# A second small table looked up by one-hot products for the last two tiles, and a sixth raw buffer

## The diff under test

Two tables instead of one are late: gathered for tiles 0 and 1, looked up by one-hot products for tiles 2 and 3. The second is built on VectorE and ScalarE after the last group of tile 2, and its products follow the first layer of tile 1. Tiles 2 and 3 gather 16 tables each, grouped 4, 4, 4, 3, 1 instead of 4, 4, 4, 4, 1. There are six raw buffers instead of five. For the last tile the turn and the bias of the tile before come ahead of the first gram round, and the second layer ahead of the second gram round. The last z_hi is written in two pieces, and the first layer starts on the first of them. ScalarE issues the load of table 0 after `minus_row` instead of before it. The short warm-up has 34 products instead of 40.

```diff
--- before.py
+++ after.py
@@ -45,10 +45,10 @@
 POSITIONS = [0] + [f + 1 for f in ONE_HOT] + [f + 1 for f in GATHERED]
 FIRST_GATHERED = 1 + len(ONE_HOT)
 
-LATE_TABLE = GATHERED[-1]
+LATE_TABLES = GATHERED[-2:]
 LATE_FROM = 2
 LATE_SAMPLES = BATCH // TILES * (TILES - LATE_FROM)
-LOOKED_UP = ONE_HOT + [LATE_TABLE]
+LOOKED_UP = ONE_HOT + LATE_TABLES
 LATE = len(ONE_HOT)
 
 PER_FILL = 4
@@ -60,6 +60,8 @@
 ROUNDS = 2
 Z_CHUNKS = -(-FEATURES // CLASSES)
 
+Z_FIRST = 3
+
 W1_PIECE = 2
 W1_PIECES = -(-Z_CHUNKS // W1_PIECE)
 HALF = P // 2
@@ -67,15 +69,33 @@
 TWO_BY_SCALAR = (0, 1, 2, 3, 4, 5, 6)
 LOW_PART_AT = 4
 ALTERNATE = (7, 8)
-RAW_BUFFERS = 5
+RAW_BUFFERS = 6
 IDS_BUFFERS = 4
 WARM_UP = 24
-SHORT_WARM_UP = 40
+SHORT_WARM_UP = 34
 
 
 def group(t, k):
 
-    return [i for i in GROUPS[k] if t < LATE_FROM or GATHERED[i] != LATE_TABLE]
+    if t < LATE_FROM:
+        return list(GROUPS[k])
+    first = (0, 4, 8, 12, 15, len(GATHERED) - len(LATE_TABLES))
+    return list(range(first[k], first[k + 1]))
+
+
+def group_of(t, i):
+
+    return [k for k in range(len(GROUPS)) if i in group(t, k)][0]
+
+
+def slot(n):
+
+    return n % 2 if n < LATE else 0
+
+
+def user_before(n):
+
+    return n - 2 if n <= LATE else n - 1
 
 
 def order_of_work():
@@ -86,18 +106,21 @@
     gram = [[("gram", t, r) for r in range(ROUNDS)] for t in range(TILES)]
     last_turns = [("turn", LAST, half) for half in range(2)]
 
-    late = ("one_hot", LATE)
+    late = [("one_hot", LATE + i) for i in range(len(LATE_TABLES))]
     items = [look_ups[0], ("bottom",)]
     between = g[0] + g[1][:2]
     for n, look_up in enumerate(look_ups[1:]):
         items += [look_up] + between[n:n + 1]
 
 
-    items += [gram[0][0], bottom[0], gram[0][1]] + g[1][2:] + [layer1[0], late]
+    items += [gram[0][0], bottom[0], gram[0][1]] + g[1][2:] + [layer1[0], late[0]]
     for t in range(1, TILES):
-        items += [gram[t][0], turn[t - 1], bias[t - 1], bottom[t], gram[t][1], layer2[t - 1]]
+        if t == LAST:
+            items += [turn[t - 1], bias[t - 1], gram[t][0], bottom[t], layer2[t - 1], gram[t][1]]
+        else:
+            items += [gram[t][0], turn[t - 1], bias[t - 1], bottom[t], gram[t][1], layer2[t - 1]]
         if t == 1:
-            items += g[2] + [layer1[1]]
+            items += g[2] + [layer1[1], late[1]]
         elif t == 2:
             items += g[3][:3] + [layer1[2]] + g[3][3:]
     items += [layer1[LAST], last_turns[0], bias[LAST], last_turns[1], layer2[LAST]]
@@ -107,7 +130,7 @@
 def order_of_loads():
 
     return ([("table", n) for n in range(len(ONE_HOT))] + [("w1", i) for i in range(W1_PIECES)] +
-            [("table", LATE)])
+            [("table", LATE + i) for i in range(len(LATE_TABLES))])
 
 
 STAGES = ("layer1", "turn", "layer2", "bias", "bottom_product")
...
@@ -377,7 +401,7 @@
                 for k in range(len(GROUPS)):
                     if t >= 2:
 
-                        pool.wait_ge(filled, FILLS.index(("group", t - 2, k)) + 1)
+                        pool.wait_ge(filled, FILLS.index(("group", t - 2, group_of(t - 2, group(t, k)[-1]))) + 1)
                     for i in group(t, k):
                         f = GATHERED[i]
                         pool.indirect_dma_start(
@@ -398,15 +422,15 @@
                 dst = feat[:, :, 0].rearrange("d (p t) -> d p t", t=TILES)
             elif item[0] == "one_hot":
                 src, dst = bank[:], feat[:, :, 1 + item[1]]
-                if item[1] == LATE:
+                if item[1] >= LATE:
                     src = bank[:, 0:LATE_SAMPLES].rearrange("d (b t) -> d b t", t=TILES - LATE_FROM)
-                    dst = late(feat[:, :, FEATURES - 1])
+                    dst = late(feat[:, :, FEATURES - len(LATE_TABLES) + item[1] - LATE])
             elif item[0] == "turn":
                 empty_turn(engine, item, bank)
                 return
             else:
                 _, t, k = item
-                count, first = len(group(t, k)), FIRST_GATHERED + GROUPS[k][0]
+                count, first = len(group(t, k)), FIRST_GATHERED + group(t, k)[0]
                 src = bank[:, 0:count * P].rearrange("d (i p) -> d p i", i=count)
                 dst = feat[:, t::TILES, first:first + count]
             copy_on(engine)(dst, src).then_inc(emptied[engine], 1)
@@ -467,7 +491,7 @@
             def make_one_hot(n):
 
                 if n >= 2:
-                    dve.wait_ge(filled, looked_up(n - 2))
+                    dve.wait_ge(filled, looked_up(user_before(n)))
                 dve.wait_ge(ids_spread[n], 16)
                 for at, c in enumerate(by_vector(n)):
                     if at == LOW_PART_AT and n >= 2:
...
@@ -502,6 +526,8 @@
                         empty_fill(dve, 0, n)
                     if item[0] == "one_hot" and item[1] + 2 < len(ONE_HOT):
                         make_one_hot(item[1] + 2)
+                    if item == ("group", LATE_FROM, len(GROUPS) - 1):
+                        make_one_hot(LATE + 1)
                     for i in range(W1_PIECES):
                         if W1_AFTER[i] == n:
                             split_w1(i)
@@ -551,8 +577,8 @@
 
                 act.wait_ge(table_loaded[n], 32)
                 if n >= 2:
-                    act.wait_ge(filled, looked_up(n - 2))
-                nc.scalar.copy(table_hi[0:SPREAD, n % 2], raw("table", n)[0:SPREAD]).then_inc(table_hi_ready, 1)
+                    act.wait_ge(filled, looked_up(user_before(n)))
+                nc.scalar.copy(table_hi[0:SPREAD, slot(n)], raw("table", n)[0:SPREAD]).then_inc(table_hi_ready, 1)
 
                 act.wait_ge(ids_spread[n], 16)
                 for at, c in enumerate(by_scalar(n)):
@@ -570,9 +596,9 @@
                 act.wait_ge(w1_loaded[i], 16)
                 nc.scalar.copy(w1_part(w1_hi, i), raw("w1", i)).then_inc(w1_hi_ready, 1)
 
-            load_table(act, 0)
             act.wait_ge(row_number_ready, 1)
             nc.scalar.mul(minus_row[:], row_number[:], -1.0).then_inc(minus_row_ready, 1)
+            load_table(act, 0)
             act.wait_ge(minus_row_ready, 1)
             act.wait_ge(one_ready, 1)
             split_table(0)
@@ -584,6 +610,8 @@
                         empty_fill(act, 1, n)
                     if item[0] == "one_hot" and item[1] + 2 < len(ONE_HOT):
                         split_table(item[1] + 2)
+                    if item == ("group", LATE_FROM, len(GROUPS) - 1):
+                        split_table(LATE + 1)
                     for i in range(W1_PIECES):
                         if W1_AFTER[i] == n:
                             split_w1(i)
@@ -596,7 +624,12 @@
                     act.wait_ge(z_ready[1], ROUNDS * t + r + 1)
                     if t >= 2:
                         act.wait_ge(layer1_done, t - 1)
-                    nc.scalar.copy(round_of(z_hi[:, t % 2], r), z[:, :, :, r]).then_inc(z_hi_ready, 1)
+                    if (t, r) == (LAST, ROUNDS - 1):
+                        nc.scalar.copy(round_of(z_hi[:, t % 2], r)[:, 0:Z_FIRST], z[:, 0:Z_FIRST, :, r]).then_inc(z_hi_first_ready, 1)
+                        nc.scalar.copy(round_of(z_hi[:, t % 2], r)[:, Z_FIRST:Z_CHUNKS],
+                                       z[:, Z_FIRST:Z_CHUNKS, :, r]).then_inc(z_hi_ready, 1)
+                    else:
+                        nc.scalar.copy(round_of(z_hi[:, t % 2], r), z[:, :, :, r]).then_inc(z_hi_ready, 1)
                     if t == 0 and r == ROUNDS - 1:
                         split_table(LATE)
                 elif item[0] == "layer1":
...
@@ -703,8 +736,14 @@
                     pe.wait_ge(w1_lo_ready, W1_PIECES)
                 for bank, columns in layer1_parts(t):
                     into = bank[:, columns]
-                    pe.wait_ge(z_hi_ready, ROUNDS * (t + 1))
+                    if t == LAST:
+                        pe.wait_ge(z_hi_ready, ROUNDS * t + 1)
+                        pe.wait_ge(z_hi_first_ready, 1)
+                    else:
+                        pe.wait_ge(z_hi_ready, ROUNDS * (t + 1))
                     for g in range(Z_CHUNKS):
+                        if t == LAST and g == Z_FIRST:
+                            pe.wait_ge(z_hi_ready, ROUNDS * (t + 1))
                         nc.tensor.matmul(into, z_hi[:, t % 2, g], w1_hi[:, g, columns], start=False, stop=False)
                         nc.tensor.matmul(into, z_hi[:, t % 2, g], w1_lo[:, g, columns], start=False, stop=False)
                     pe.wait_ge(z_lo_ready, ROUNDS * (t + 1))
```

More of the change, by code:

```diff
@@ L205, in build @@
         one = sb("one", [P, 1])
-        hits = sb("hits", [P, len(LOOKED_UP), CHUNKS])
+        hits = sb("hits", [P, len(LOOKED_UP), CHUNKS - 1])
         distance = sb("distance", [P, BATCH], mybir.dt.bfloat16)
@@ L259, in build @@
         z_hi_ready = sem("z_hi_ready")
+        z_hi_first_ready = sem("z_hi_first_ready")
         z_lo_ready = sem("z_lo_ready")
@@ L302, in samples_looked_up @@
         def samples_looked_up(n):
-            return LATE_SAMPLES if n == LATE else BATCH
```

(15 more changed lines are left out.)

## What the kernel has to compute

```python
e = jnp.stack([tbl_f[ids[:, f]] for f in range(26)], axis=1)      # 26 tables of 1000 to 125000 rows x 128
all_emb = jnp.concatenate([r_bottom_output[:, None, :], e], axis=1)   # (512, 27, 128)
gram = jnp.einsum('bfd,bgd->bfg', all_emb, all_emb)
z = gram[:, _TRIU_I, _TRIU_J]                                     # 351 pairs, triu_indices(27, k=1)
h = jnp.concatenate([z, r_bottom_output], axis=1)
h = jnp.maximum(h @ W_top1 + b_top1, 0.0)                         # (479, 512)
h = jnp.maximum(h @ W_top2 + b_top2, 0.0)                         # (512, 256)
y = h @ W_top3                                                    # (256, 1)
```

## Baseline

| | before |
|---|---|
| median of 3 runs | 118.68 us (118.26 to 119.13) |
| profiled execution | 118.58 us |
| span in the profile | 116.7 us |
| granted TensorE clock | 0.998 |
| TensorE busy | 101.2 us (87%) |
| VectorE busy | 83.8 us (72%) |
| ScalarE busy | 79.1 us (68%) |
| GpSimd busy | 70.7 us (61%) |

### Its profile

How to read it: one execution, slowest core, us unless ns; L and a number is a source line. 1 busy time by engine, 2 the same in 40 slices (tenths; PEclk the granted TensorE clock), 3 DMA queues, 4 the chain that set the end, 5 groups by cost and what they waited for, 6 DMA issues and landing times.

```text
span 116.7 us, 3696 instructions
## 1 busy us (share of the span) xinstructions
PE 101.2 (87%) x1533; PEld 81.7 (70%) x1533; DVE 83.8 (72%) x220; ACT 79.1 (68%) x155; POOL 70.7 (61%) x78
## 2 busy tenths in 40 slices
PE   5999999699898979969749999989997796896992
PEld 5999876466585747656648977867766685695981
DVE  2089999999999999876599595970659504768141
ACT  3199799999999999996693776840568303792130
POOL 2367777776777678777777777777777760000000
PEclk9999999999999999999999999999999999999999
DMA  2999999999999651992211222122222110000000
GB/s 37 287 273 300 266 251 238 218 245 242 220 295 376 239 140 45 263 313 59 63 46 45 60 55 53 45 51 66 55 51 66 46 45 22 6 6 8 0 0 1
DMA packets 6766, 14.87 MB, mean 127 GB/s; under 512 B 1943, under 2 KB 2584, under 8 KB 6749
## 3 DMA queue, kind: packets, MB, share of 16 engines
q1 hardware_dynamic: 4354, 9.53, 31.0%
q0 software_dynamic: 2240, 4.59, 15.5%
q10 hardware_dynamic: 154, 0.51, 1.3%
HBM read 14.62 MB, written 0.00 MB: 125 GB/s over the span
## 4 chain that ended last, share of the span: by engine, by line
PE 39%; ACT 31%; issue 11%; DVE 10%; POOL 4%; DMA 2%; DVEq 0%; POOLq 0%; ACTq 0%
ACT feat L412 9%; DVE z L440 9%; PE gram_ps L679 7%; ACT distance L563 6%; ACT table_hi L555 5%; PE h_ps L749 4%; PE h_ps L708 4%; ACT one_hot L566 4%; PE h_ps L747 4%; PE h_ps L709 3%; PE h_ps L712 3%; POOL rows_sb L383 3%; ACT z_hi L599 2%; ACT w_hi L571 2%; DMA rows_sb<-tbl,ids_sb 2%
## 5 line engine op out<-in xcount | busy, mean ns | idle before, releaser
L383 POOL DMA_INDIRECT rows_sb<-tbl,ids_sb x70 | 69.9, 998 | 24.5 <-issue 20.1
L477 DVE TENSOR_SCALAR_CACHE_REDUCE one_hot<-ids_spread_sb,row_number 125x512 fp32r<-125x512 int32 (+1 forms) x50 | 33.4, 729 | 4.4 <-DMA ids_spread_sb<-ids_by_table 4.4
L660 PE MATMUL fill_ps<-one_hot,table_hi 125*128 125x512 f32 (+1 forms) x72 | 21.1, 409 | 3.4 <-DVE one_hot L477 3.4
L440 DVE COPY z<-gram_ps 27x112 f32<-27x112 f32 x64 | 16.8, 262 | 5.8 <-PE gram_ps L679 5.0
L440 ACT COPY z<-gram_ps 27x112 f32<-27x112 f32 x64 | 15.4, 241 | 7.4 <-PE gram_ps L679 6.7
L412 ACT COPY feat<-fill_ps 128x512 f32<-128x512 f32 (+2 forms) x24 | 18.9, 841 | 2.2 <-PE fill_ps L642 1.4
L660 PEld LDWEIGHTS fill_ps<-one_hot,table_hi 125*128 125x128 f32 x72 | 12.0, 188 | 9.3 <-DVE one_hot L477 7.8
L664 PE MATMUL fill_ps<-one_hot,table_lo 125*128 125x512 f32 (+1 forms) x72 | 17.1, 379 | 0.0
L679 PEld LDWEIGHTS gram_ps<-feat 128*27 128x27 f32 x1024 | 10.8, 104 | 6.9 <-issue 5.4
L679 PE MATMUL gram_ps<-feat 128*27 128x27 f32 x1024 | 13.0, 193 | 2.6 <-ACT feat L412 1.6
L664 PEld LDWEIGHTS fill_ps<-one_hot,table_lo 125*128 125x128 f32 x72 | 13.0, 188 | 2.8 <-DVE table_lo L487 0.2
(11 more groups left out here) (65 smaller groups left out, 126.9 us busy)
## 6 DMA issues: line engine op xcount, KB each, us to landing
raw_sb<-tbl SPq DMA_DIRECT2D x7, 448.0 KB
ids_spread_sb<-ids_by_table SPq DMA_DIRECT2D x9, 256.0 KB, 8.5
rows_sb<-tbl,ids_sb POOLq DMA_INDIRECT x70, 5.6
raw_sb<-w SPq DMA_DIRECT2D x2, 512.0 KB, 5.4
h<-w SPq DMA_DIRECT2D x1, 512.0 KB, 7.5
w_sb<-w SPq DMA_DIRECT2D x1, 512.0 KB
raw_sb<-tbl ACTq DMA_DIRECT2D x1, 448.0 KB
h<-tbl SPq DMA_DIRECT2D x1, 448.0 KB
```

The costliest lines, as they stand in the source:

```text
L383: pool.indirect_dma_start(rows_sb[:, t % 2, i, :], None, tables[f], bass.IndirectOffsetOnAxis(ap=ids_sb[:, t, f:f + 1], axis=0),).then_inc ...
L440: last = copy_on(engine)(dst, src.rearrange("f s g -> f g s"))
L477: nc.vector.tensor_scalar(chunk, ids_looked_up(n), this_row, 0.0, ALU.is_equal, ALU.add, accum_out=hits[0:SPREAD, n, c:c + 1]).then_inc(on ...
L660: nc.tensor.matmul(into, table_hi[0:SPREAD, m % 2, c], one_hot_chunk(m, c), start=(c == 0), stop=False)
```

## Expected

VectorE and ScalarE bound the kernel up to 50 us, then TensorE, with gathers only near the end; +3.0 - 1.1 - 0.5 - 0.3 = +1.1, shaded to +0.4, gave 119.1 us, range 117.2 to 120.6.

## Measured

New time over old: 1.0635, so slower.

The changed kernel takes 126.65 us, the median of 5 runs (125.88 to 126.82); the kernel before took 119.13 us in the same comparison (118.26 to 121.39). The ratio is 1.0635, with a 95% interval of 1.057 to 1.07: slower by over 6%. The profiled execution took 126.82 us, its span is 124.9 us, and the mean granted clock is 0.959, where it was 0.998 before.

The account below looks back on a forecast made before the run.

Parts of the forecast that it names:

- the one on the start: At the start: ids no longer behind table 0, ScalarE's table later, warm-up ends 0.6 us earlier; 0.3 us gain counted.
- the way to a faster kernel: At the start: first ids land 1.5 us earlier, VectorE passes all on, 117.2 us; faster by over 1% given 0.28.
- The second late look-up: Before the gram of tile 2: 2.1 us of TensorE products plus 0.9 us waiting for the copy, so plus 3.0.
- Its VectorE work: Building the second late table on VectorE: an estimated 4.5 us, which fits under the first layer of tile 1.
- The two gathers fewer: Near the end: gather stream ends 2.5 us earlier, but TensorE gains only about 1.1 us from its waits for rows.
- the wait of 1.47 us: TensorE's wait for rows ahead of 91.17: the high part of z would keep 0.7 us or so of it.
- The tail: At the last tile: new order an estimated 0.3 us and split of z_hi an estimated 0.2, a gain of 0.5.
- the order itself: In the last tile: the turn's work leaves VectorE's path, second-round copies wait only for the gram; 0.3 us gained.
- The split of the high part: In the last tile: splitting z_hi gives an estimated 0.2 us.
- Shading the sum: Over the whole kernel: the sum of +1.1 was lowered to +0.4 because the start may give more.

## Looking back

### Why the prediction was wrong

The forecast was 119.1 us, between 117.2 and 120.6; measured were 126.65 us.

**The main cause of the measured outcome is the place of one DMA issue.** The change lets ScalarE issue the load of the first table after a small multiplication, at 1.87 us instead of 0.73 us, and so behind the two broadcast loads of ids that SyncE issues at 1.18 us. The first table then reached ScalarE at 11.65 us instead of 5.89 us, and the first gram started 5.3 us later. With only this issue put back the changed kernel took 121.36 us instead of 126.65 us, and its first gram came at 51.45 us instead of 56.77 us; with only this issue moved, the kernel before took 123.75 us instead of 118.62 us, with the first gram at 56.33 us instead of 51.48 us. With the late issue kept and SyncE's loads from the broadcasts of ids on held behind it, the table was there at 6.94 us, the first gram came at 53.01 us, and the kernel took 123.06 us.

**The step that failed** was the one on the start. The prediction said that the ids no longer stand behind table 0, that ScalarE's table comes later, and that a shorter warm-up gives 0.3 us; it gave the later table no price at all, and so counted the start as a gain of 0.3 us. The range ended 1.5 us above the forecast. The directions of the two arrivals were right, the size was not: the ids came 0.64 us earlier (VectorE started at 5.62 us instead of 6.26 us), the table 5.76 us later, and the start as a whole lost 5.3 us. The warm-up did end its short products 0.64 us earlier (5.16 instead of 5.80 us), but with the late table nothing waited for them, and with the load put back the first gram came at 51.45 us against 51.48 us before, so they gave nothing there either. What the runs showed in place of the missing price: table 0's queue moved nothing between 2 and 5 us while the engines were 56% busy. The Trainium skill, page "DMA: Bandwidth & Descriptors", section "Queues, rings and completion order", says that each DMA engine goes round between the queue rows that have work for it, packet by packet. The trace fits that only from 6 us on, when both queues moved (58 and 50 packets between 6 and 7 us). From 2 to 5 us it shows no such turns: a queue with a load issued at 1.87 us moved nothing for 3 us on engines with idle time. Why the load was held, no run here shows, and the cause of that stays open; that the order against the loads on SyncE's queue is what matters, the run with the late issue kept and SyncE's loads held behind it shows.

**Why it was not caught up.** From 20 to 50 us ScalarE is busy 9.8 to 9.9 of every 10 us, before and after. With ScalarE 5.8 us late, VectorE stood 3.02 us for the high part of the first table, and TensorE 2.21 us; VectorE, busy 10.00 us between 30 and 40 us in the kernel before, was busy 9.58 us in the changed one. The prediction saw such a chain as the way to a faster kernel, through VectorE: "VectorE, busy without a gap, passes all of it on". VectorE's earlier ids gave nothing, because it waits for ScalarE; the delay went through ScalarE. The 117.2 us named for that case is also the 118.7 us of the kernel before less 1.5 us alone; with the prediction's own other terms it would have been 118.6 us.

**The clock.** After TensorE's pause the granted clock was 0.50 from 15 to 20 us, that is 1.2 GHz. It looks like the culprit and is not: with the load alone moved in the kernel before, the clock stayed at 1.00 through the start, and the first gram still came at 56.33 us, 0.44 us sooner than in the changed kernel. The fall at the end of the span did cost: after a pause of 1.94 us, products of 256 columns in the last first layer followed each other every 0.21 us instead of 0.12 us, and from the start of that layer to the end of the span it took 11.58 us instead of 10.19 us, 1.4 us more. The Trainium skill, page "TensorE: Matmul & The Clock Gate", section "Part 1: The HAM clock gate", gives 1.2 GHz after idleness, 2.4 GHz when busy, and a start-to-start time of the columns over 1.2 GHz while cold: 213 ns for 256 columns, an estimate from that page with which the trace's 0.21 us agrees.

**The second late look-up** was priced rightly. The prediction gave 2.1 us of products and 0.9 us until the gram, 3.0 us together. From the first gram of tile 1 to that of tile 2 the changed kernel took 2.98 us more than before; with the load put back, the version with one late table was 2.8 us shorter there than the one with two. Its VectorE work, forecast at 4.5 us, took 3.9 us (83.36 to 87.28) and did fit under the first layer: VectorE took up its half of that layer's output at 87.28 us, 0.11 us after ScalarE.

**The two gathers fewer** were forecast to give 1.1 us back. The stretch from tile 2 to tile 3 became 0.88 us shorter; and the new order of the last tile works 0.4 us against that. Between the two versions with the early load and one or two late tables it was 1.24 us. TensorE has no wait for rows left, where it had 1.47 and 0.38 us. Of the wait of 1.47 us the prediction left 0.7 us to the high part of z; it was 0.48 us. So 2.8 us were paid for about 1.2, and this part alone is a loss of 1.6 us with the early start. With the late start it is more: in the kernel before with the load alone moved, TensorE no longer waits for gathered rows at all, as the gathers go on while the rest is late, and tile 1 to tile 3 takes 30.1 us (73.28 to 103.37) against 33.6 us in the changed kernel, of which the new order of the last tile is 0.4 us. There the saved gathers buy nothing.

**The tail** was forecast to gain 0.5 us by the new order and the split of the high part. From the first gram of the last tile to its first layer the changed kernel is 0.76 us shorter, but with the old order in that tile, the load put back and the rest of the change kept, that stretch was 0.6 us longer and its first gram 0.4 us earlier, so the order itself gains only 0.25 us at the full clock, near the 0.3 us forecast. The split of the high part, forecast at 0.2 us, gives 0.13 us: with the old order and the split the stretch took 8.13 us, in the kernel before 8.26 us. The prediction did not look at what the order leaves behind: the second layer of the tile before used to fill TensorE while VectorE copied, and without it TensorE pauses 1.94 us instead of 1.16 us. In the profiled execution the clock fell after it and took 1.4 us.

Put together: +5.3 at the start, +0.2 to tile 1, +3.0, -0.9, -0.8, +1.4 make the 8.2 us of span. Without the start and the clock's fall at the end the sum is +1.5 us, near the +1.4 that the prediction has without its term for the start. That nearness is in part luck: the -0.9 is not the gathers' gain here, since the kernel before with only its load moved, and all its gathers, is 1.4 us shorter in that stretch (15.44 against 16.83 us). Shading the sum from +1.1 to +0.4 for a hoped gain at the start went the wrong way.

### What to carry to other kernels

When the first compute waits for a load, look at what is issued ahead of it on every queue, and price a move of that issue by the landing time, not by how much later it is issued: here 1.1 us of issue became 5.8 us of landing. Where an engine is full for the whole stage, as ScalarE was here, a late first operand is not caught up, and it can make savings of another stream (here two gathers) worthless, because that stream is no longer last. Before TensorE's filler work is moved for a shorter path, look at the pause that it leaves: 0.25 us won at the full clock stands against 1.4 us in an execution where the clock fell.

### What was not expected of the hardware

- A load of 0.51 MB issued on ScalarE's queue at 1.87 us, 0.7 us behind two broadcast loads on SyncE's queue, moved no packet from 2 to 5 us while the 16 engines were 56% busy, and its consumer could start only at 11.65 us. Issued ahead of the broadcasts, which were held back to 2.27 us, at the same 1.87 us, 128 of its 154 packets had moved by 5 us, and the consumer started at 6.94 us.
- The same pause does not always make the clock fall: after 1.93 or 1.94 us ahead of the last first layer it fell in two of five profiled executions. Ahead of the first layer of tile 0 it fell in three of four with a pause of 1.97 to 2.06 us and in none of four with 1.74 or 1.75 us, and in one execution with pauses of 1.68 and 1.02 us at the start it did not fall there. Where it fell ahead of the last first layer, that was 1.4 us on a span of 124.9 us, about the size of the spread between executions of one kernel.
